# The order in which graph attention visits its destination columns: two long runs in place of seven shorter ones

**Profile.** One profiled execution on the slowest core, in us unless ns is written; L12 is line 12 of the kernel. 1 busy time (PEld: TensorE's weight loads), 2 busy tenths in 40 slices (PEclk: granted clock), 3 DMA queues, 4 the chain that ended last, 5 costly groups with the idle time before them and its releaser, 6 DMA issues. The chain is left out here.

```text
span 4048.8 us, 50176 instructions
## 1 busy us (share of the span) xinstructions
PE 3857.9 (95%) x18592; PEld 3176.5 (78%) x18592; DVE 2531.1 (63%) x3702; ACT 1330.4 (33%) x1484; POOL 1223.1 (30%) x539
## 2 busy tenths in 40 slices
PE   6999699999999999994999999999998999996999
PEld 4666588888888888883888888888887778775887
DVE  6999699899898989973664442333433333333444
ACT  1111466666666666651222211110100212112000
POOL 0688798898988940000000000000000000000000
PEclk7999899999999999996999999999999999997999
DMA  9544636327336465544665544765323767565222
GB/s 267 108 64 64 120 68 131 49 44 146 54 71 116 93 128 135 139 104 136 194 186 155 157 138 126 195 183 148 89 85 96 210 179 187 156 175 153 81 81 71
DMA packets 440960, 514.43 MB, mean 127 GB/s; under 512 B 285462, under 2 KB 335764, under 8 KB 438719
## 3 DMA queue, kind: packets, MB, share of 16 engines
q1 hardware_dynamic: 263919, 510.11, 46.3%
q0 software_dynamic: 176800, 1.07, 4.9%
HBM read 336.38 MB, written 160.93 MB: 123 GB/s over the span
## 5 line engine op out<-in xcount | busy, mean ns | idle before, releaser
L1382 POOL DMA_INDIRECT counts<-gat_add,gat_cell x425 | 1167.1, 2746 | 300.6 <-issue 235.2
L1469 PE MATMUL gat_acc<-gat_xp,gat_flipped 125*125 125x257 f32 x5000 | 1222.0, 381 | 2.7 <-DMA gat_xp<-xp 1.6
L1469 PEld LDWEIGHTS gat_acc<-gat_xp,gat_flipped 125*125 125x125 f32 x5000 | 878.4, 188 | 106.6 <-ACT gat_flipped L1009 3.2
L1979 PE MATMUL chain_acc<-region,chain_x_hi 128*125 128x512 f32 x1600 | 509.2, 400 | 18.2 <-DVE region L1843 18.2
L1009 ACT ACTIVATE gat_flipped<-gat_turned 125x375 f32<-125x375 f32 (+1 forms) x800 | 372.5, 493 | 464.8 <-PE gat_turned L1457 463.7
L1848 DVE TENSOR_TENSOR chain_x_lo<-chain_flat,chain_x_hi 128x1000 fp32r<-128x1000 f32 x100 | 119.9, 1199 | 604.8 <-ACT chain_x_hi L1747 604.8
L1457 PEld LDWEIGHTS gat_turned<-ident,gat_wt 125*125 125x125 f32 x2500 | 397.5, 188 | 78.2 <-issue 27.0
L1457 PE MATMUL gat_turned<-ident,gat_wt 125*125 125x125 f32 x2500 | 402.9, 273 | 29.0 <-DVE gat_wt L1294 29.0
L1287 DVE SCALAR_TENSOR_TENSOR gat_wt<-gat_wt 125x3125 f32<-125x3125 f32 x100 | 341.5, 3415 | 93.8 <-ACT gat_wt L997 92.1
L1935 POOL TENSOR_TENSOR chain_rstd<-chain_var,chain_minus_half 125x1 f32<-125x1 f32 x50 | 29.2, 584 | 1206.7 <-DVE chain_var L1796 1206.7
L2162 PE MATMUL spread_acc<-region,spread_c_hi 125*125 125x512 f32 x1600 | 375.0, 396 | 11.7 <-DVE spread_c_lo L2126 11.7
(11 more groups left out here) (186 smaller groups left out, 4979.0 us busy)
## 6 DMA issues: line engine op xcount, KB each, us to landing
gat_cnt<-counts SPq DMA_DIRECT2D x50, 683.6 KB
spread_xin<-x SPq DMA_DIRECT2D x75, 448.0 KB
x<-spread_out SPq DMA_DIRECT2D x75, 448.0 KB
chain_xc<-x SPq DMA_DIRECT2D x50, 448.0 KB
gat_xp<-xp SPq DMA_DIRECT2D x15, 1456.0 KB
gat_xp<-xp SPq DMA_DIRECT2D x15, 1344.0 KB
gat_srow<-score_rows SPq DMA_DIRECT2D x14, 1367.2 KB
gat_x<-in_x SPq DMA_DIRECT2D x25, 448.0 KB
```

The source lines that it names most:

```text
L1382: nc.gpsimd.indirect_dma_start(counts, bass.IndirectOffsetOnAxis(cell[:, q:q + 1], 0), add[:, q:q + 1], None, compute_op=ALU.add).then_inc ...
L1469: last = nc.tensor.matmul(acc[0:P, j, 0:C + 1], flipped[:, c % BUFS, b - START[c], :], xps[j][:, b, :], start=(b == 0), stop=(b == NB - 1))
L1979: last = nc.tensor.matmul(acc[0:P, b, span], left[:, b, c, :], right[p % 2][:, c, span], start=(c == 0 and m == 0), stop=(c == KC - 1 and ...
```

**Old kernel.**

- median of 3 runs: 4043.72 us (4042.93 to 4044.24)
- profiled execution: 4050.59 us
- its span in the profile: 4048.8 us
- TensorE (PE) busy: 3857.9 us, 95%
- VectorE (DVE) busy: 2531.1 us, 63%
- ScalarE (ACT) busy: 1330.4 us, 33%
- GpSimd (POOL) busy: 1223.1 us, 30%

**Task.**

```python
def _L0_gnn_ref(x, edge_index, W, att_src, att_dst, bias):   # N = 3125, E = 50000, H = 4, C = 256
    xp = (x @ W).reshape(N, H, C)
    a_src = jnp.einsum('nhc,hc->nh', xp, att_src)
    a_dst = jnp.einsum('nhc,hc->nh', xp, att_dst)
    ...
    e = jax.nn.leaky_relu(a_src[src] + a_dst[dst], NEG_SLOPE)
    m = jax.ops.segment_max(e, dst, num_segments=N)
    ee = jnp.exp(e - m[dst])
    z = jax.ops.segment_sum(ee, dst, num_segments=N)
    alpha = ee / z[dst]
    msgs = xp[src] * alpha[:, :, None]
    out = jax.ops.segment_sum(msgs, dst, num_segments=N)
    out = out.reshape(N, H * C) + bias
    return jax.nn.relu(out)
...
x = x + _L0_gnn_ref(_layernorm(x, axis=-1), edge_index, ...)
```

**Patch.** The list of run lengths is cut from seven entries to two. Both sum to 25. The lists derived from it, such as the visits, the first visit of each run and the visits that meet a column first, follow by the same code. The visits were 7 columns for pair 0, 7 + 5 for pair 1, 5 + 4 for pair 0 and so on; now they are 16 for pair 0, 16 + 9 for pair 1, 9 for pair 0.

```diff
 CUT = 4
 GW = 2 * C
 XP_CUT = START[CUT]
-RUNS = [7, 5, 4, 3, 2, 2, 2]
+RUNS = [16, 9]
 ORDER = [b for i in range(12) for b in (i, 13 + i)] + [12]
```

**Outcome.** The edit cost 2.5% of the run time.

| | before | after |
|---|---|---|
| median | 4043.98 us (4 runs, 4042.93 to 4047.24) | 4144.09 us (4 runs, 4139.28 to 4148.15) |
| ratio to before | | 1.0246, 95% interval 1.0228 to 1.0263 |
| span of the profiled execution | 4048.8 us | 4143.4 us |
| TensorE busy | 3857.9 us | 3865.2 us |
| data moved by DMA | 514.43 MB | 466.80 MB |

The account below looks back on a forecast made before the run. TensorE was taken to set attention's pace, with visit 15 now held up by GpSimd's late scatters. Delays of 144 and 96 us were weighed to +114, less 3 for degree sums, giving 4155 us, range 4115 to 4200.

Parts of the forecast that it names:

- the run switches hold nothing to win: Attention stage: TensorE is busy throughout 670 to 1000 us, so switching between runs costs nothing that can be won back.
- The allowance of 3 us: End of the attention stage: degree sums move off the end, allowed as a gain of 3 us.
- Which visit decides and when it wants its counts: Visit 15 needs about 286 scatter steps, issued near 980 us at today's pace, but wants its counts at 834: 144 us late.
- what follows keeps TensorE's pace: Behind visit 15, 34 visits follow at TensorE's pace, 27.4 us a visit, so everything moves with the delay.
- The pace of the scatters: GpSimd's scatter steps: 3.4 us today, about 2.85 in the stall; delays of 144 and 96 us, weighed to +114.
- a last wanted step at 930 us: GpSimd's last scatter step needed by visit 15, put at about 930 us at 2.85 us a step, a delay of 96.
- The reason given for the speed-up: GpSimd speeds up when the other engines idle: 2.3 us a step before attention, 3.4 beside it, about 2.85 in the stall.
- The rival of a time near 4040 us: Scatters freed of repeated 2.8 MB reloads keep up with visits, no stall, 4040 us; within 0.2% was given 3%.

**Why the prediction was right, and which terms were off.**

**The main cause.** With the first run stretched from 7 to 16 new columns, attention reaches columns faster than GpSimd's scatters fill them, and waits. With the change in place, but the counts of visits 10 to 15 taken from columns that had landed long before (six columns then get the weights of others in one pair of heads; all instructions and sizes stay), the kernel took 4041.93 us against 4144.09 with the change as it is and 4044.1 before it (19 runs). So the whole loss of 100 us is waiting for counts. VectorE, which waited for no counts before, waits for them five times, 108.2 us, and TensorE's wait for weights grows from 29.0 to 120.4 us.

**That the run switches hold nothing to win: right.** TensorE was busy for all of the stretch from 670 to 1000 us before the change and waited 1.6 us for reloaded rows. The change saves 47.6 MB of transfers. With runs of 7, 9 and 9 columns the kernel took 4043.79 us, the same as before.

**The allowance of 3 us, for degree sums that are made from the last new column's counts and so move off the end of the stage: not seen.** The kernel with runs of 7, 9 and 9 and the one with landed counts were 0.3 and 2.2 us below the 4044.1 us of before, inside their intervals. No run separates this term.

**Which visit decides and when it wants its counts: right.** The prediction took visit 15, the last of the 16 new columns, as the one that decides, and put the time at which its counts are wanted at 834 us into the span. Before the change VectorE's mask of that visit started at 835.80 us. After the change the load of its counts went out at 931.25 us and the mask started at 937.06, 101.3 us later. With a first run of 13 columns the mask of its last new column came 42.8 us late and the kernel lost 46 us; with one of 25, 255.1 us late and 262 us lost. So the price follows the lateness of the last new column, and is not a price per column.

**That what follows keeps TensorE's pace: right.** Behind visit 15 nothing waits for counts. TensorE goes on 96.7 us later than before (943.85 against 847.12 us), and from there to the start of its last turning takes 988.6 us in both kernels.

**The pace of the scatters: the term that was mis-sized.** The prediction reckoned a delay of 144 us at the pace beside full attention (3.4 us a step; its own times, 980 less 834, give 146) and of 96 us if GpSimd speeds up to 2.85 us while the others idle, and then took 114 us between the two. GpSimd ran at the faster pace:

```profile
670.00:960.00 290.00, 253.22 (x101) 0.84 0.29 42
```

These are its scatters (L1382) in the changed kernel, 290/101 = 2.87 us each, and TensorE was held up by 96.7 us. With 96 us, less the 3, the forecast would have been 4137 us; with 114 it was 4155, and 4144.09 was measured. The prediction gave no ground for the weight on the unchanged pace.

That the 96 us fit so closely is in part luck. They rest on a last wanted step at 930 us, but 89 steps (from 197 issued by 670 us to 286) at 2.85 us end at 924. GpSimd did issue its 286th step at 922.99 us; the load went out 8.3 us behind it, for which the prediction had no term, and so at 931.25. On the other side the mask at 835.80 us wanted its load by 830.0 (5.8 us ahead) and not 834, and TensorE made up for that, as VectorE had been some 5 us ahead of it. The reason given for the speed-up, that the others idle, was also only partly borne out by its own row: in the stretch before attention with 2.3 us a step VectorE was busy for 194.71 of 200 us, so it counts what VectorE runs (see the last part).

**Not in the prediction: TensorE's clock.** The granted clock from 700 to 900 us fell from 1.00 to 0.81, between the two levels of 1.2 and 2.4 GHz, in the stalls in which TensorE idled. Its two groups in attention were 10.5 us longer busy (1222.0 to 1228.4 us for the products, 402.9 to 407.0 for the turning). With the landed counts the clock was 1.00 again. While the next load waits for GpSimd, a slower TensorE only fills the idle time; only what lies behind the last stall can add to the end. There the same 5445 products and turnings took 986.17 us of TensorE before and 988.65 after:

```profile
847.10:1835.70 988.60, 986.17 (x5445) 876.86 (x5444) 876.47 (x760) 647.26 (x716) 545.47 (x179) 1.00 0.51 104
...
943.80:1932.50 988.70, 988.65 (x5445) 878.57 (x5446) 867.57 (x759) 647.54 (x716) 411.31 (x134) 0.99 0.30 65
```

These 2.5 us are made up by as much less idle time, 1.6 us of it the wait for reloaded rows that the change removed. No run separated the clock from the waits.

**The rival of a time near 4040 us, in which scatters freed of the reloads keep up: wrong.** The speed-up is real, 72 of GpSimd's instructions from 700 to 900 us in place of 60, but does not come from lighter DMA traffic. In the kernel before, GpSimd issued its scatters at one pace beside light traffic and beside nearly three times as much (43 and 122 GB/s):

```profile
700.00:800.00 100.00, 89.32 (x30) 1.00 0.28 43
...
900.00:1000.00 100.00, 87.90 (x30) 1.00 0.66 122
```

What changed in the stalls is that VectorE was idle, busy for 111.37 us of 700 to 900 in place of 180.84. The prediction is right in direction, cause and range; its centre was 11 us too high.

**What to carry to other kernels.**

Where one engine produces in order and others consume, a count of how often data is reused need not say anything about the time; plot when each piece is first wanted against when it is there, and let the consumer alternate between new and already landed pieces so that it never overtakes. Long runs save reloads only where reloads are waited for. When a stall is priced, the producer's pace should be looked for in stretches in which the consumer idles as well, in the share in which it will idle, and not averaged with the pace of today; and a pace from another stage need not hold, as here 2.3 us a step beside a busy VectorE before attention and 2.87 us in the stalls beside a half idle one.

**What the runs showed of the hardware.**

A scatter of 125 entries takes GpSimd 1.97 us while VectorE is idle, and 3.53 and 4.04 us where it begins beside two instructions of VectorE. The timeline of the changed kernel at the end of the first stall (start, duration):

```profile
743.99 1.97 POOL L1382 DMA_INDIRECT counts<-gat_add,gat_cell  x1 [0.31 <-issue]
...
747.58 3.42 DVE L1272 CUSTOM_DVE_ANT_0 gat_wt<-gat_srow,gat_gone 125x3125 f32<-125x3125 f32 x1
748.80 4.04 POOL L1382 DMA_INDIRECT counts<-gat_add,gat_cell  x1 [0.31 <-issue]
...
751.37 3.52 DVE L1294 TENSOR_TENSOR gat_wt<-gat_wt,gat_cnt 125x1625 f32<-125x1625 f32 x2
753.14 1.98 POOL L1382 DMA_INDIRECT counts<-gat_add,gat_cell  x1 [0.30 <-issue]
...
755.42 1.97 POOL L1382 DMA_INDIRECT counts<-gat_add,gat_cell  x1 [0.30 <-issue]
...
755.97 3.41 DVE L1287 SCALAR_TENSOR_TENSOR gat_wt<-gat_wt 125x3125 f32<-125x3125 f32 x1
757.70 3.53 POOL L1382 DMA_INDIRECT counts<-gat_add,gat_cell  x1 [0.31 <-issue]
```

The scatter that starts at 748.80 us lasts 4.04 and ends at 752.84, 1.84 us behind the end of VectorE's L1272 (751.00). The one at 757.70 ends at 761.23, 1.85 us behind the end of L1287 (759.38). Both look like a wait until VectorE's instruction ends and then nearly a whole scatter. The one at 753.14 runs beside L1294 and takes 1.98 us, not delayed at all, and neither is the one at 755.42 (1.97 us), which had begun before L1287 did. So it matters which instruction of VectorE runs and which of the two begins first, and not only that VectorE is busy; no run here separated the instructions. The stretch before attention in the kernel before says the same, all engines: VectorE is busy for 194.71 of 200 us with other instructions, and the 86 instructions of GpSimd there are its scatters, 2.3 us each:

```profile
200.00:400.00 200.00, 195.68 (x805) 135.19 (x805) 194.71 (x870) 30.45 (x65) 171.32 (x86) 1.00 0.41 64
```

The Trainium skill, page "SBUF — State Buffer", section "SBUF: two separate sides", says that VectorE and GpSimd share a port pair that one of them holds for a whole instruction, and that VectorE takes it in its two-port modes or, against a GpSimd operation that reads SBUF, with two SBUF inputs. The trace agrees for L1287, which reads two inputs from SBUF and held the scatter back until 759.38 us. It does not for L1294, which also has two SBUF inputs and delayed nothing (1.98 us), nor for the scatter at 755.42 us: it had begun first, and yet L1287, which began 0.55 us into it, took its usual 3.41 us. There the measurement decides.

The matmuls right behind a stall run at about half pace. Six products of L1469 took 1.47 us before the first stall and 2.78 us behind it, in the timeline of the changed kernel:

```profile
733.51 1.47 PE L1469 MATMUL gat_acc<-gat_xp,gat_flipped 125*125 125x257 f32 x6
...
754.27 2.78 PE L1469 MATMUL gat_acc<-gat_xp,gat_flipped 125*125 125x257 f32 x6
```

The granted clock in the windows around them (the figure behind GpSimd's) stood at its upper level, 1.00, while TensorE worked. It fell once TensorE idled (0.76 from 735 to 740 us), was at the lower level, 0.50 (1.2 GHz), by 745 us and for the first 3.8 us of its work behind the stall, and at 1.00 again from 759.40 us:

```profile
730.00:735.00 5.00, 4.98 (x28) 4.09 (x26) 0.00 (x0) 4.01 (x4) 4.09 (x3) 1.00 0.16 1
735.00:740.00 5.00, 0.00 (x0) 0.00 (x0) 0.00 (x0) 0.00 (x0) 4.39 (x3) 0.76 0.21 1
745.00:750.00 5.00, 0.00 (x0) 0.00 (x0) 3.40 (x2) 0.00 (x0) 4.39 (x3) 0.50 0.53 93
753.20:757.00 3.80, 3.73 (x11) 3.15 (x12) 3.63 (x6) 0.59 (x1) 3.50 (x2) 0.50 0.22 1
759.40:765.00 5.60, 5.60 (x33) 4.96 (x32) 5.53 (x6) 4.18 (x5) 4.99 (x3) 1.00 0.08 0
```
